# A query-softmax attention stage: score banks used in place, evacuations and masks on ScalarE, reciprocals in PSUM

## The chip, the cores and the metric

The kernel runs on one NeuronCore of a Trainium2 chip. A core has TensorE (PE, with a weight-load side PEld), VectorE (DVE), ScalarE (ACT), GpSimd (POOL) and SyncE (SP, which issues the DMAs here). The metric is the device time of one execution in microseconds. The program is a four-layer network with a cross attention and a feed-forward block in each layer. The change touches the attention of the second layer (called L1, `query_softmax_attention`) and nothing else.

## The reference, cut to what matters

There are 32 batch entries ("samples" below), 56 queries and 1500 context rows of 128 features in each, 16 heads of 8 features. What the stage computes, written out for one sample:

```
q = xn @ Wq + bq                         # 56 x 128
k = ctx @ Wk + bk                        # 1500 x 128
v = ctx @ Wv + bv                        # 1500 x 128
s[h] = k[:, h] @ q[:, h].T / sqrt(8)     # 1500 x 56 for each of 16 heads
p[h] = softmax over the 56 QUERIES of s[h]      # each context row is normalised by itself
out[h] = p[h].T @ v[:, h]                # 56 x 8
```

The softmax runs along the queries, so a tile of context rows is complete by itself: its top and its sum need no other tile.

## The kernel before, in words

**Tiles.** A sample's 1500 context rows are 12 tiles of 125 (`NT = 12`, `KT = 125`). One tile is called an item, `s`, and a step of the loop over tiles is called slot `t` (0 to 11). There are 32 x 12 = 384 items. `over_pairs` runs the samples in pairs; all engines run the same loop in order, tied by semaphores (`reach`).

**An item on each engine.** The engines work on different items in one slot:
- TensorE, slot of item `s`: the scores of item `s` (four f16 matmuls of 224 columns into two PSUM banks, `TOP_BANK`, 16 heads x 56 queries); then `subtract` for item `s-1`: in two other banks (`SUB_BANK`) it writes minus the top of each head through an identity (`identh`, `ntop`, 448 columns) and adds the same scores to it a second time; then at most one side product; then `output` for item `s-5`.
- VectorE: the tops of item `s` (`ntop`, L892), then `normalise` for item `s-3`: the last sum `z` (L868), its reciprocal `rz` (L870) and the scaled values `vz` (L873).
- ScalarE: the exponentials of item `s-1` (L790), 896 columns out of `SUB_BANK`.
- GpSimd: three folds of the exponentials of an item, 448, 224 and 112 columns (L841, L844, L848), so that VectorE has only 7 columns a head left to sum.

**What waits for what.** `subtract` of an item waits until the exponentials of the item before it have left `SUB_BANK`. `normalise(s-3)` waits for the last fold of item `s-3`. The engines are otherwise strictly in order.

**Side work for the next sample** (`Front`). Keys are made in three products of 500 columns (slots 1, 3, 5: `ITEM_AT`), values in three products of four matmuls (slots 7, 9, 11), all through one PSUM bank. ScalarE writes the high f16 part of a key piece (`key_hi`, L608), VectorE the low part (`key_lo`, L615) and the values with their bias (`value`, L644). After the third low part SyncE issues 16 small DMAs (`stack`, L582) that lay the key parts out as `ks`; the first scores of the next sample wait for them (`stacked`). GpSimd makes the masked queries `qx` (L437) in slot 1, and masks the output of the finished sample (`mask`, L824) after ScalarE has copied it out (L798); VectorE adds it up (L881) and stores it (L884).

The lines the argument touches most are the two waits of `subtract` and the waits ahead of the last fold and of `vz`; they stand in the printed code.

Of the kernel before, what the change touches and what calls it, by code (L numbers as in the profile page):

```python
# [14 lines left out]
F16 = mybir.dt.float16  # L15
# [7 lines left out]
D = 128  # L23
# [5 lines left out]
KT = 125  # L29
# [512 lines left out]
class Front:  # L542
# [4 lines left out]

    ITEMS = 6  # L550

    def __init__(self, nc, sb, sem, weights, bank, bv_columns, keys_by_pool):
        self.nc, self.bank, self.weights = nc, bank, weights
# [4 lines left out]
        self.v = [sb(f"v{i}", [KT, NT, D]) for i in range(2)]  # L558
        self.weights_in = sem("weights_in")
# [3 lines left out]
        self.whole = [sb(f"k{i}", [D, LK]) for i in range(2)] if keys_by_pool else None  # L563
        self.paired = sem("k_paired")
        self.ready, self.hi_done, self.free = sem("side_ready"), sem("khi_done"), sem("side_free")
# [7 lines left out]

    def stack(self, sp, k, j):

        if self.whole:
            reach(sp, self.paired, k, 6, 3 * (j + 1))
        else:
            reach(sp, self.free, k, 2 * self.ITEMS, self.ITEMS * j + 3)
# [8 lines left out]
    def product(self, pe, k, j, i):  # L588

        nc = self.nc  # L590
        if i == 0:
            pe.wait_ge(self.ctxT_in[j], (k + 1) * 16)
        reach(pe, self.free, k, 2 * self.ITEMS, self.ITEMS * j + i)
        if i < 3:
            nc.tensor.matmul(self.bank[:, 0:500], self.wk[:], self.ctxT[j][:, i * 500:(i + 1) * 500],
                             start=True, stop=True).then_inc(self.ready, 1)
        else:
            for n in range(4):
                t = 4 * (i - 3) + n
                last = nc.tensor.matmul(self.bank[0:KT, n * D:(n + 1) * D],  # L600
                                        self.ctxT[j][:, t * KT:(t + 1) * KT], self.wv[:], start=True, stop=True)
            last.then_inc(self.ready, 1)

    def key_hi(self, act, k, j, i):
# [3 lines left out]
        self.nc.scalar.activation(self.k[j][0][:, i * 500:(i + 1) * 500], self.bank[:, 0:500], ACT.Identity,  # L608
                                  bias=self.bk[:]).then_inc(self.hi_done, 1)

    def key_lo(self, dve, k, j, i):

        reach(dve, self.hi_done, k, 6, 3 * j + i + 1)
        s = slice(i * 500, (i + 1) * 500)
        self.nc.vector.scalar_tensor_tensor(self.k[j][1][:, s], self.bank[:, 0:500], self.bk[:], self.k[j][0][:, s],  # L615
                                            ALU.add, ALU.subtract).then_inc(self.free, 1)

    def whole_key(self, act, k, j, i):
        reach(act, self.ready, k, 2 * self.ITEMS, self.ITEMS * j + i + 1)
        if not (isinstance(k, int) and k == 0):  # L620
            reach(act, self.paired, k - 1, 6, 3 * (j + 1))
        self.nc.scalar.activation(self.whole[j][:, i * 500:(i + 1) * 500], self.bank[:, 0:500], ACT.Identity,
                                  bias=self.bk[:]).then_inc(self.free, 1)

    def key_pair(self, pool, k, j, i, ones):
        reach(pool, self.free, k, 2 * self.ITEMS, self.ITEMS * j + i + 1)
        if not (isinstance(k, int) and k == 0):
            self.stacked(pool, k - 1, j)
        s = slice(i * 500, (i + 1) * 500)
        whole, hi, lo = self.whole[j][:, s], self.k[j][0][:, s], self.k[j][1][:, s]  # L630
        self.nc.gpsimd.tensor_tensor(hi, whole, ones[:, 0:1].broadcast_to([D, 500]), ALU.mult).then_inc(self.hi_done, 1)
        reach(pool, self.hi_done, k, 6, 3 * j + i + 1)
        self.nc.gpsimd.tensor_tensor(lo, whole, hi, ALU.subtract).then_inc(self.paired, 1)

    def plain_value(self, act, k, j, i):
        reach(act, self.ready, k, 2 * self.ITEMS, self.ITEMS * j + i + 1)
        t = 4 * (i - 3)
        self.nc.scalar.activation(self.v[j][:, t:t + 4, :].rearrange("p t n -> p (t n)"), self.bank[0:KT, :],
                                  ACT.Copy).then_inc(self.free, 1)

    def value(self, dve, k, j, i):
        reach(dve, self.ready, k, 2 * self.ITEMS, self.ITEMS * j + i + 1)
        t = 4 * (i - 3)
        self.nc.vector.tensor_tensor(  # L644
            self.v[j][:, t:t + 4, :], self.bank[0:KT, :].rearrange("p (t n) -> p t n", t=4),
            self.bv[0:KT, :].unsqueeze(1).broadcast_to([KT, 4, D]), ALU.add).then_inc(self.free, 1)
# [7 lines left out]
def query_softmax_attention(ph, name, xnT, ctxT_d, stack, attnT, query_weights, proj, scale, ident, own, psum):  # L654
# [9 lines left out]
    with ExitStack() as ctx:  # L664
        sb = lambda n, s, dt=F32: ctx.enter_context(nc.sbuf_tensor(f"{name}_{n}", s, dt))
        sem = lambda n: ph.semaphore(f"{name}_{n}")
        front = Front(nc, sb, sem, proj, psum[:, 6, :], D, False)
# [3 lines left out]
        ox, own_ox, attn = sb("ox", [D, GH, LQ]), sb("own_ox", [D, GH, LQ]), sb("attn", [D, LQ])  # L671
# [7 lines left out]
        rz = [sb(f"rz{i}", [KT, H]) for i in range(2)]  # L679
        (ident_done, s_ready, top_done, sub_ready, exp_done, half_done, quarter_done, tree_done,  # L680
         z_done, rz_done, vz_done, o_ready, o_done, qx_done, own_done, picked,
# [3 lines left out]
             "own_done", "picked", "attn_done"))  # L685

        ITEM_AT = {1: 0, 3: 1, 5: 2, 7: 3, 9: 4, 11: 5}
        TOP_BANK, SUB_BANK = 0, 2
# [24 lines left out]
        def _(pe):  # L713
            q.products(pe)
            pe.wait_ge(front.weights_in, 64)
            for i in range(6):
                front.product(pe, 0, 0, i)
            pe.wait_ge(ident_done, 1)
# [6 lines left out]
            def subtract(k, s):  # L725
# [4 lines left out]
                reach(pe, exp_done, k, 2 * NT, s)  # L730
# [2328 lines left out]
```

## Time and profile before

| what | value |
|---|---|
| median of the runs | 4578.38 us (3 runs, 4573.85 to 4582.45) |
| the profiled execution's own time | 4585.01 us |
| its span, first to last instruction | 4583.2 us |
| mean granted clock of TensorE | 0.929 |
| PE / DVE / ACT / POOL busy, share of the span | 85% / 65% / 46% / 42% |
| the stage of the change, first tops to last fold | about 652 to 1615 us |

The whole-span shares mix stages with different limits; in the 40 slices of the page the stage of the change is slices 6 to 14, where PE, DVE and POOL all read 9 tenths. How to read the rows further down: a row of the timeline has start, duration, engine and line, the operation with what it writes and reads, how many were merged into it, and in brackets the idle time before it with its releaser. The mean of a group is in ns.

### The profile page before, as it was taken

The page shows a single profiled execution, that of the slowest core. Times are in us where ns is not written, and L with a number is a line of the kernel's source. Part 1 is how long each engine was busy: PE and PEld are TensorE (multiplying, and loading weights), DVE is VectorE, ACT ScalarE, POOL GpSimd, SP SyncE. Part 2 cuts the span into 40 slices and gives each one's busy share as a digit, 9 for nine tenths or more (in the row PEclk, how much of TensorE's full clock was granted, in tenths as well). Part 3 has the DMA queues.
Part 4 walks back from the last instruction along what each step waited for, and adds up shares of the span by engine and source line. Part 5 has one row for each costly group of instructions (what it writes and reads, how often), then busy time and mean ns, then how long its engine had stood idle before and what let it go on. Part 6 is the DMA issues. An engine that isn't in the chain of part 4 may idle for free. (4 is left out here: it accounts for less than half of the span.)

```text
span 4583.2 us, 105468 instructions
## 1 busy us (share of the span) xinstructions
PE 3902.5 (85%) x37118; PEld 2740.0 (60%) x37118; DVE 2998.1 (65%) x5889; ACT 2096.9 (46%) x4037; POOL 1905.2 (42%) x1887
## 2 busy tenths in 40 slices
PE   7775769999999937879999999999977999999857
PEld 4553545555655516648777777777843555555536
DVE  1114449999999963358777777777826767777653
ACT  1112324444444433336566565665613665666533
POOL 0002639999999954222222322323202333333243
PEclk8887979999999969989999999999988999999979
DMA  4553133223332210151111111111132222222211
GB/s 115 142 138 105 38 86 80 71 73 80 80 80 71 64 53 25 34 195 62 66 52 63 66 62 66 59 55 66 35 138 66 80 68 76 75 76 75 63 55 51
DMA packets 223932, 344.36 MB, mean 75 GB/s; under 512 B 25987, under 2 KB 156800, under 8 KB 222882
## 3 DMA queue, kind: packets, MB, share of 16 engines
q1 hardware_dynamic: 216934, 326.46, 24.7%
q0 software_dynamic: 6720, 13.78, 1.1%
q8 instruction: 225, 3.69, 0.3%
q14 instruction: 53, 0.43, 0.0%
HBM read 210.09 MB, written 40.83 MB: 55 GB/s over the span
## 5 line engine op out<-in xcount | busy, mean ns | idle before, releaser
L1235 ACT ACTIVATE a_pThi<-psum 125x512 f16<-125x512 f32 x672 | 380.8, 601 | 508.8 <-PE psum L1116 508.8
L790 ACT ACTIVATE a_p<-psum 125x896 f32<-125x896 f32 x384 | 352.3, 917 | 556.0 <-PE psum L722 556.0
L722 PE MATMUL psum<-a_qx,a_ks 128*125 128x224 f16 x3072 | 503.4, 265 | 78.3 <-DVE a_ntop L892 73.3
L1799 DVE TENSOR_REDUCE a_tops<-psum 112x2 f32<-112x1000 f32 x384 | 444.1, 1196 | 173.2 <-PE psum L1566 173.2
L1337 DVE TENSOR_REDUCE a_tops<-psum 128x1 f32<-128x500 f32 x672 | 437.0, 679 | 174.2 <-PE psum L1103 174.2
L722 PEld LDWEIGHTS psum<-a_qx,a_ks 128*125 128x125 f16 x3072 | 358.0, 136 | 270.8 <-DVE a_ntop L892 167.0
L1103 PE MATMUL psum<-a_cThi,a_qx 128*128 128x500 f16 x1344 | 444.4, 386 | 74.2 <-issue 70.5
L1134 PE MATMUL psum<-a_vhi,a_pThi 125*128 125x128 f16 x2688 | 474.3, 219 | 0.4 <-DVE a_a L1318 0.4
L1134 PE MATMUL psum<-a_vhi,a_pTlo 125*128 125x128 f16 x2688 | 472.7, 219 | 0.0
L1134 PE MATMUL psum<-a_vlo,a_pThi 125*128 125x128 f16 x2688 | 472.4, 219 | 0.0
L1695 ACT ACTIVATE a_p<-psum 125x448 f32<-125x448 f32 x768 | 375.7, 541 | 164.0 <-PE psum L1603 159.3
L841 POOL TENSOR_TENSOR a_f<-a_p 125x448 f32<-125x448 f32 x384 | 441.4, 1150 | 17.7 <-ACT a_p L790 15.1
L892 DVE TENSOR_REDUCE a_ntop<-psum 125x16 bf16<-125x896 f32 x384 | 415.5, 1082 | 23.8 <-PE psum L722 23.4
L1286 DVE TENSOR_TENSOR a_pTlo<-psum,a_pThi 125x512 f16<-125x512 f32 x672 | 422.7, 684 | 1.0 <-ACT a_pThi L1235 0.4
L1251 ACT ACTIVATE a_p<-psum,a_shift 128x1000 f32<-128x1000 f32 x448 | 393.8, 893 | 19.2 <-DVE a_shift L1347 19.2
L1116 PE MATMUL psum<-ident,a_p 128*125 128x128 f32 x2688 | 383.5, 280 | 0.0
L1116 PEld LDWEIGHTS psum<-ident,a_p 128*125 128x125 f32 x2688 | 352.8, 191 | 33.1 <-issue 3.5
L1051 POOL TENSOR_TENSOR a_cThi<-a_ctxT,ones 128x1500 f16<-128x1500 f32 x32 | 86.0, 2686 | 631.1 <-PE psum L1103 560.2
L1731 POOL TENSOR_TENSOR a_khi<-a_k,ones 128x500 f16<-128x500 f32 x96 | 97.9, 1020 | 518.5 <-ACT a_k L1673 518.5
L733 PE MATMUL psum<-a_ntop,a_ident 125*125 125x448 bf16 x768 | 273.4, 356 | 4.5 <-ACT a_p L790 0.6
L1134 PEld LDWEIGHTS psum<-a_vlo,a_pThi 125*128 125x128 f16 x2688 | 263.4, 98 | 5.1
L1134 PEld LDWEIGHTS psum<-a_vhi,a_pThi 125*128 125x128 f16 x2688 | 262.4, 98 | 0.6 <-issue 0.6
(371 smaller groups left out, 8633.5 us busy)
## 6 DMA issues: line engine op xcount, KB each, us to landing
a_ctxT<-in_ctxT SPq DMA_DIRECT2D x96, 750.0 KB, 4.3
a_ks<-a_khi SPq DMA_DIRECT2D x512, 93.8 KB, 2.1
a_ks<-a_klo SPq DMA_DIRECT2D x384, 93.8 KB, 2.1
sa_ctxT<-in_ctxT SPq DMA_DIRECT2D x32, 750.0 KB, 15.1
sa_cx<-in_ctx SPq DMA_DIRECT2D x32, 750.0 KB
a_cx<-in_ctx SPq DMA_DIRECT2D x32, 750.0 KB
qx_scratch<-a_stage SPq DMA_DIRECT2D x4, 3584.0 KB, 11.2
a_qx<-qx_scratch SPq DMA_DIRECT2D x32, 448.0 KB, 3.6
```

The costliest lines, as they stand in the source:

```text
L722: return nc.tensor.matmul(out[:, g % 2 * GQ:(g % 2 + 1) * GQ], front.ks[j][:, g, t * KT:(t + 1) * KT], qx[j][:, g, :], **flags)
L841: nc.gpsimd.tensor_tensor(f28[s % 2][:], pt[:, :, 0:28], pt[:, :, 28:56], ALU.add).then_inc(half_done, 1)
L892: nc.vector.tensor_reduce(ntop[s % 2][:].rearrange("p (a h) -> p a h", a=2), psum[0:KT, TOP_BANK:TOP_BANK + 2, 0:HALF].rearrange("p a (h q ...
L1103: last = nc.tensor.matmul(psum[:, m, 0:500], qx[j][:, q, r * 128:(r + 1) * 128], cT[j][c][:, keys], start=n == 0, stop=n == 2)
L1116: last = nc.tensor.transpose(psum[0:KT, T_BANK + i, m * D:(m + 1) * D], p[s % 2][:, t * KT:(t + 1) * KT], ident[:])
L1134: last = nc.tensor.matmul(psum[:, O_BANK, 0:c.stop - c.start], pT[s % 2][x][:, t, :], vs[j][y][:, t, c], start=t == 0 and n == 0, stop=t = ...
L1235: nc.scalar.activation(pT[s % 2][0][:, 4 * i:4 * i + 4, :].rearrange("p t n -> p (t n)"), psum[0:KT, T_BANK + i, :], ACT.Copy).then_inc(hi ...
L1251: nc.scalar.activation(p[s % 2][:].rearrange("p (a n) -> p a n", a=3)[:, at:to, :], psum[:, at:to, 0:500], ACT.Exp, bias=shift[:, s:s + 1] ...
L1286: nc.vector.tensor_tensor(pT[s % 2][1][:, t, :], psum[0:KT, T_BANK + i, :].rearrange("p (t n) -> p t n", t=4), pT[s % 2][0][:, t, :], ALU. ...
L1337: nc.vector.tensor_reduce(tops[:, s, m:m + 1], psum[:, m, 0:500], AX.X, ALU.max).then_inc(tops_done, 1)
L1695: nc.scalar.activation(p[s % NP][:, 2 * a:2 * a + 2, :].rearrange("p g n -> p (g n)"), bank(n)[0:KT, 0:HALVES], ACT.Exp, scale=scale).then ...
L1799: nc.vector.tensor_reduce(tops[0:QTOP, 2 * half:2 * half + 2, i, m], psum[0:QTOP, pair_at(n):pair_at(n) + 2, 0:500], AX.X, ALU.max).then_i ...
```

## The change

The change does the following, all in the L1 attention:
1. **Scores in place.** Item `s` has its own pair of banks, `2 * (s % 2)` and the next. The scores stay there; `subtract` adds the negated tops onto them (two matmuls of 448 columns) and no longer repeats the four score matmuls. The scores of item `s` wait for the exponentials of item `s-2` (`exp_done`), in place of the tops of item `s-1`; `subtract` no longer waits for exponentials.
2. **GpSimd does the three folds alone.** `queries` and `mask` leave it. ScalarE makes the masked queries in four activations with a per-partition scale (one each in slots 1 to 4) and masks the output in four activations while copying it out of PSUM, in slot 4.
3. **ScalarE evacuates all side products.** The low key part comes from PSUM after TensorE has subtracted the high part there (`rest`, a 500-column f16 matmul with minus the identity, slots 2, 4, 6); the value bias is put there ahead of the value products by a 512-column matmul; the values are then a plain copy on ScalarE. Two banks (6 and 7) alternate. The third low key part is written in slot 6 where it was in slot 5.
4. **Reciprocals in PSUM.** `rz` lies in bank 5, so `vz` reads one operand from SBUF and one from PSUM.

The core of the diff:

```diff
     def product(self, pe, k, j, i):
+        bank = self.banks[i % 2]
-        reach(pe, self.free, k, 2 * self.ITEMS, self.ITEMS * j + i)
+        reach(pe, self.free, k, 2 * self.ITEMS, self.ITEMS * j + i - 1)
...
+            nc.tensor.matmul(bank[0:KT, :], self.share[:, 0:KT], self.bias[:].unsqueeze(1).broadcast_to([D, 4, D]),
+                             start=True, stop=False, skip_group_check=True)
...
-    def key_lo(self, dve, k, j, i):
-        reach(dve, self.hi_done, k, 6, 3 * j + i + 1)
...
+    def rest(self, pe, k, j, i):
+        reach(pe, self.hi_done, k, 6, 3 * j + i + 1)
+        self.nc.tensor.matmul(self.banks[i % 2][:, 0:500], self.minus[:], self.k[j][0][:, i * 500:(i + 1) * 500],
+                              start=False, stop=True, skip_group_check=True).then_inc(self.rest_ready, 1)
+    def key_lo(self, act, k, j, i):
+        reach(act, self.rest_ready, k, 6, 3 * j + i + 1)
+        self.nc.scalar.activation(self.k[j][1][:, i * 500:(i + 1) * 500], self.banks[i % 2][:, 0:500], ACT.Identity,
                                   bias=self.bk[:]).then_inc(self.free, 1)
...
-        rz = [sb(f"rz{i}", [KT, H]) for i in range(2)]
+        rz = [psum[0:KT, 5, H * i:H * (i + 1)] for i in range(2)]
...
         ITEM_AT = {1: 0, 3: 1, 5: 2, 7: 3, 9: 4, 11: 5}
-        TOP_BANK, SUB_BANK = 0, 2
+        REST_AT = {2: 0, 4: 1, 6: 2}
...
                 reach(pe, top_done, k, 2 * NT, s + 1)
-                reach(pe, exp_done, k, 2 * NT, s)
                 for a in range(2):
-                    out = psum[0:KT, SUB_BANK + a, :]
-                    nc.tensor.matmul(out[:, 0:HALF], identh[:],
-                                     ntop[s % 2][:, 8 * a:8 * a + 8].unsqueeze(2).broadcast_to([KT, 8, LQ]),
-                                     start=True, stop=False)
-                    for g in range(2):
-                        last = score(out, j, t, 2 * a + g, start=False, stop=g == 1)
+                    last = nc.tensor.matmul(psum[0:KT, 2 * (s % 2) + a, 0:HALF], identh[:],
+                                            ntop[s % 2][:, 8 * a:8 * a + 8].unsqueeze(2).broadcast_to([KT, 8, LQ]),
+                                            start=False, stop=True, skip_group_check=True)
...
-                        reach(pe, top_done, k, 2 * NT, s)
+                        reach(pe, exp_done, k, 2 * NT, s - 1)
...
+                        if t in REST_AT and not last_sample:
+                            front.rest(pe, *after(k, j), REST_AT[t])
...
+            def queries(k, j, g):
+                own_queries = nc.scalar.activation(qx[j][:, :, g * LQ:(g + 1) * LQ],
+                                                   stack[:, :, bass.ds((2 * k + j) * LQ, LQ)], ACT.Identity,
+                                                   scale=own[:, g:g + 1])
...
+                for h in range(GH):
+                    last = nc.scalar.activation(own_ox[:, h, :], psum[:, 4, h * LQ:(h + 1) * LQ], ACT.Identity,
+                                                scale=own[:, h:h + 1])
...
-                        if t in ITEM_AT and ITEM_AT[t] < 3 and not last_sample:
-                            front.key_hi(act, *after(k, j), ITEM_AT[t])
+                        if 1 <= t <= GH and not last_sample:
+                            queries(*after(k, j), t - 1)
+                        if t in REST_AT and not last_sample:
+                            front.key_lo(act, *after(k, j), REST_AT[t])
+                        if t in ITEM_AT and not last_sample:
+                            if ITEM_AT[t] < 3:
+                                front.key_hi(act, *after(k, j), ITEM_AT[t])
+                            else:
+                                reach(act, vz_done, k, 2 * NT, NT * j)
+                                front.value(act, *after(k, j), ITEM_AT[t])
...
-                        if t == LAG and not first:
-                            mask(k, j)
-                        if t == 1 and not last_sample:
-                            queries(*after(k, j))
```

TensorE's order in slots 6 and 7 of the first sample, before. `a_qx,a_ks` are scores, `a_ntop` the negated tops, `a_wv` a value product, `a_p,a_vz` the output.

```order
L722 MATMUL psum<-a_qx,a_ks 125x224 x4
L733 MATMUL psum<-a_ntop,a_ident 125x448
L722 MATMUL psum<-a_qx,a_ks 125x224 x2
L733 MATMUL psum<-a_ntop,a_ident 125x448
L722 MATMUL psum<-a_qx,a_ks 125x224 x2
L748 MATMUL psum<-a_p,a_vz 32x224 x4
L722 MATMUL psum<-a_qx,a_ks 125x224 x4
L733 MATMUL psum<-a_ntop,a_ident 125x448
L722 MATMUL psum<-a_qx,a_ks 125x224 x2
L733 MATMUL psum<-a_ntop,a_ident 125x448
L722 MATMUL psum<-a_qx,a_ks 125x224 x2
L600 MATMUL psum<-a_wv,a_ctxT 125x128 x4
```

The same two slots in the changed kernel, with `a_khi,a_minus` the `rest` matmul and `a_bv_pair,a_share` the value bias:

```order
L716 MATMUL psum<-a_qx,a_ks 125x224 x4
L725 MATMUL psum<-a_ntop,a_ident 125x448 x2
L624 MATMUL psum<-a_khi,a_minus 128x500
L738 MATMUL psum<-a_p,a_vz 32x224 x4
L716 MATMUL psum<-a_qx,a_ks 125x224 x4
L725 MATMUL psum<-a_ntop,a_ident 125x448 x2
L605 MATMUL psum<-a_bv_pair,a_share 125x512
L609 MATMUL psum<-a_wv,a_ctxT 125x128 x4
L738 MATMUL psum<-a_p,a_vz 32x224 x4
```

The four repeated scores are gone from each slot, and slot 6 has gained the third `rest`, which stands ahead of that slot's output.

ScalarE's order around slot 4 of the second sample, before: exponentials, the output copied out (`a_ox`), exponentials, the third high key part.

```order
L790 ACTIVATE a_p<-psum 125x896
L798 ACTIVATE a_ox<-psum 128x224
L790 ACTIVATE a_p<-psum 125x896
L608 ACTIVATE a_khi<-psum,a_bk 128x500
L790 ACTIVATE a_p<-psum 125x896 x6
```

In the changed kernel, from slot 4 to slot 7:

```order
L798 ACTIVATE a_p<-psum 125x896
L807 ACTIVATE a_own_ox<-psum,own 128x56 x4
L784 ACTIVATE a_qx<-stack,own 128x4x56
L630 ACTIVATE a_klo<-psum,a_bk 128x500
L798 ACTIVATE a_p<-psum 125x896
L618 ACTIVATE a_khi<-psum,a_bk 128x500
L798 ACTIVATE a_p<-psum 125x896
L630 ACTIVATE a_klo<-psum,a_bk 128x500
L798 ACTIVATE a_p<-psum 125x896
L636 ACTIVATE a_v<-psum 125x512
```

Slot 4 now has six more activations between two exponentials where it had one, and the third low key part stands behind the exponentials of slot 6.

## Rows read from the trace of the kernel before

**Rows 1.** Busy time by engine, steady stretch (window, length, busy, PEclk, DMA share, GB/s).

```profile
700.00:1500.00 800.00, 737.62 (x6553) 476.67 (x6551) 735.62 (x1492) 347.36 (x424) 746.53 (x1012) 1.00 0.30 78
```

**Rows 2.** Timeline of GpSimd: two successive first folds.

```profile
1587.00 1.13 POOL L841 TENSOR_TENSOR a_f<-a_p 125x448 f32<-125x448 f32 x1
...
1589.28 1.14 POOL L841 TENSOR_TENSOR a_f<-a_p 125x448 f32<-125x448 f32 x1
```

**Rows 3.** By line, stage of the change: count, ns min/median/max, first and last start.

```profile
L437 POOL TENSOR_TENSOR a_qx<-stack,own x31: 1678/1680/1684, 659.0 to 1561.6; 128x896 f16<-128x896 f32 x28, 128x896 f16<-128x896 f16 x3
...
L824 POOL TENSOR_TENSOR a_own_ox<-a_ox,own x31: 557/607/612, 700.4 to 1600.8; 128x224 f32<-128x224 f32 x31
...
L873 DVE TENSOR_TENSOR a_vz<-a_v,a_rz x382: 291/320/1719, 662.2 to 1613.5; 125x128 f32<-125x128 f32 x191
...
L644 DVE TENSOR_TENSOR a_v<-psum,a_bv x93: 675/677/693, 673.4 to 1584.2; 125x512 f32<-125x512 f32 x93
```

**Rows 4.** Groups by line, 700 to 1500 us: VectorE's per-item work.

```profile
L892 DVE TENSOR_REDUCE a_ntop<-psum 125x16 bf16<-125x896 f32 x319 | 345.1, 1082 | 14.4 <-PE psum L722 14.4
...
L868 DVE TENSOR_REDUCE a_z<-a_f 125x16 f32<-125x112 f32 x319 | 81.8, 257 | 0.0
L870 DVE RECIPROCAL a_rz<-a_z 125x16 f32<-125x16 f32 x320 | 81.0, 253 | 11.1
```

**Rows 5.** Timeline in the last sample, without side work: subtract and exponentials.

```profile
1590.11 0.92 ACT L790 ACTIVATE a_p<-psum 125x896 f32<-125x896 f32 x1 [1.13 <-PE psum L722]
...
1591.17 0.37 PE L733 MATMUL psum<-a_ntop,a_ident 125*125 125x448 bf16 x1
...
1592.16 0.92 ACT L790 ACTIVATE a_p<-psum 125x896 f32<-125x896 f32 x1 [1.13 <-PE psum L722]
```

**Rows 6.** Timeline of TensorE: slots 0, 1 and 11 of one sample.

```profile
1013.17 0.60 PE L722 MATMUL psum<-a_qx,a_ks 128*125 128x224 f16 x4
1013.61 0.35 PE L733 MATMUL psum<-a_ntop,a_ident 125*125 125x448 bf16 x1
1013.80 0.35 PE L722 MATMUL psum<-a_qx,a_ks 128*125 128x224 f16 x2
...
1016.51 1.01 PE L595 MATMUL psum<-a_ctxT,a_wk 128*128 128x500 f32 x2
1017.45 0.58 PE L748 MATMUL psum<-a_p,a_vz 125*32 125x224 f32 x8
...
1041.94 1.05 PE L600 MATMUL psum<-a_wv,a_ctxT 128*125 128x128 f32 x8
1042.92 0.59 PE L748 MATMUL psum<-a_p,a_vz 125*32 125x224 f32 x8
1043.44 0.60 PE L722 MATMUL psum<-a_qx,a_ks 128*125 128x224 f16 x4
```

**Rows 7.** The third low key part, SyncE's 16 issues, and their landing time.

```profile
1028.81 0.74 DVE L615 SCALAR_TENSOR_TENSOR a_klo<-psum,a_bk,a_khi 128x500 f16<-128x500 f32 x1
...
1029.58 4.96 SPq L582 DMA_DIRECT2D a_ks<-a_khi  x8
1034.58 5.03 SPq L582 DMA_DIRECT2D a_ks<-a_klo  x8
...
DMA to landing us min/median/max: 2.0/2.1/3.6
```

**Rows 8.** Groups by line, whole program: ScalarE rows of other sizes and sources.

```profile
L608 ACT ACTIVATE a_khi<-psum,a_bk 128x500 f16<-128x500 f32 x96 | 64.9, 676 | 8.2 <-PE psum L595 7.9
...
L145 ACT ACTIVATE n_sq<-n_cen 128x448 f32<-128x448 f32 x32 | 18.5, 577 | 156.3 <-DVE n_cen L154 156.3
L798 ACT ACTIVATE a_ox<-psum 128x224 f32<-128x224 f32 x32 | 11.2, 351 | 6.6 <-PE psum L748 6.6
```

**Rows 9.** A stretch at a lower granted clock, and scores at the stage's start.

```profile
1700.00:2000.00 300.00, 223.35 (x1895) 172.36 (x1896) 126.12 (x182) 91.39 (x174) 109.04 (x80) 0.86 0.17 39
...
653.24 1.01 PE L722 MATMUL psum<-a_qx,a_ks 128*125 128x224 f16 x4 [1.18 <-DVE a_ntop L892]
```

More of the change, by code:

```diff
@@ L550, with __init__ @@
     ITEMS = 6
-    def __init__(self, nc, sb, sem, weights, bank, bv_columns, keys_by_pool):
-        self.nc, self.bank, self.weights = nc, bank, weights
+    def __init__(self, nc, sb, sem, weights, psum, bv_columns):
+        self.nc, self.weights = nc, weights
+        self.banks = [psum[:, 6 + i, :] for i in range(2)]
         self.wk, self.wv, self.bk, self.bv = sb("wk", [D, D]), sb("wv", [D, D]), sb("bk", [D, 1]), sb("bv", [D, bv_columns])
@@ L558, in __init__ @@
         self.v = [sb(f"v{i}", [KT, NT, D]) for i in range(2)]
+        self.bias, self.share, self.minus = (sb(n, [D, D], F16) for n in ("bv_pair", "share", "minus"))
+        self.const_done = sem("const_done")
         self.weights_in = sem("weights_in")
@@ L561, in __init__ @@
         self.ks_in = [sem(f"ks_in{i}") for i in range(2)]
-        self.whole = [sb(f"k{i}", [D, LK]) for i in range(2)] if keys_by_pool else None
-        self.paired = sem("k_paired")
-        self.ready, self.hi_done, self.free = sem("side_ready"), sem("khi_done"), sem("side_free")
+        self.ready, self.hi_done, self.rest_ready, self.free = map(
+            sem, ("side_ready", "khi_done", "rest_ready", "side_free"))
     def load_weights(self, sp):
@@ L572, in load_weights, with constants @@
         sp.dma_start(self.bv[:], bv_d.broadcast_to([D, self.bv.shape[1]])).then_inc(self.weights_in, 16)
+    def constants(self, dve, ident):
+        half = D // 2
+        self.nc.vector.memset(self.share[:], 1.0 / half).then_inc(self.const_done, 1)
+        self.nc.vector.tensor_scalar(self.minus[:], ident[:], -1.0, None, ALU.mult).then_inc(self.const_done, 1)
+        dve.wait_ge(self.weights_in, 64)
+        self.nc.vector.tensor_copy(self.bias[:], self.bv[:]).then_inc(self.const_done, 1)
+        dve.wait_ge(self.const_done, 3)
+        self.nc.vector.tensor_tensor(self.bias[half:D, :], self.bv[half:D, :], self.bias[half:D, :],
+                                     ALU.subtract).then_inc(self.const_done, 1)
     def stack(self, sp, k, j):
[L576 to L579, printed above, removed]
+        reach(sp, self.free, k, 2 * self.ITEMS, self.ITEMS * j + 3)
         for term in range(TERMS):
@@ L636, in plain_value, with value @@
+    def value(self, act, k, j, i):
         reach(act, self.ready, k, 2 * self.ITEMS, self.ITEMS * j + i + 1)
         t = 4 * (i - 3)
-        self.nc.scalar.activation(self.v[j][:, t:t + 4, :].rearrange("p t n -> p (t n)"), self.bank[0:KT, :],
+        self.nc.scalar.activation(self.v[j][:, t:t + 4, :].rearrange("p t n -> p (t n)"), self.banks[i % 2][0:KT, :],
                                   ACT.Copy).then_inc(self.free, 1)
[L641 to L646, printed above, removed]
@@ L714, in _ @@
             q.products(pe)
+            pe.wait_ge(front.const_done, 4)
             pe.wait_ge(front.weights_in, 64)
@@ L717, in _ @@
                 front.product(pe, 0, 0, i)
+                if i < 3:
+                    front.rest(pe, 0, 0, i)
             pe.wait_ge(ident_done, 1)
@@ L783, in _ @@
                 front.key_hi(act, 0, 0, i)
+                front.key_lo(act, 0, 0, i)
+            for i in range(3, 6):
+                front.value(act, 0, 0, i)
+            q.wait_stacked(act)
+            def queries(k, j, g):
+                own_queries = nc.scalar.activation(qx[j][:, :, g * LQ:(g + 1) * LQ],
+                                                   stack[:, :, bass.ds((2 * k + j) * LQ, LQ)], ACT.Identity,
+                                                   scale=own[:, g:g + 1])
+                if g == GH - 1:
+                    own_queries.then_inc(qx_done, 1)
+            for g in range(GH):
+                queries(0, 0, g)
             def exponentials(k, s):
@@ L850, in _ @@
             over_pairs(pool, step)
-            mask(NPAIR, 0)
         @block.vector
@@ L855, in _ @@
             nc.vector.tensor_copy(identh[:], ident[0:KT, 0:KT]).then_inc(ident_done, 1)
+            front.constants(dve, ident)
             q.lo(dve)
-            dve.wait_ge(front.weights_in, 64)
-            for i in range(3):
-                front.key_lo(dve, 0, 0, i)
-            for i in range(3, 6):
-                front.value(dve, 0, 0, i)
             def normalise(k, s):
@@ L899, in step @@
                             attention(k, j)
-                        if t in ITEM_AT and not last_sample:
-                            item = ITEM_AT[t]
-                            (front.key_lo if item < 3 else front.value)(dve, *after(k, j), item)
             over_pairs(dve, step)
```

90 lines of the change are left out of this document (31 added, 59 removed).

## The prediction

> **What bounds the kernel now.** I read first the busy time of each engine over the steady part of the stage. GpSimd is busy 746.5 of 800 us, TensorE 737.6, VectorE 735.6, ScalarE 347.4, with the clock at 1.00 [rows 1]: three engines look full. To see which one is, I read the rows of each by item. The masked queries come once a sample, and 31 of them start from 659.0 to 1561.6 us [rows 3], so a sample takes 902.6 / 30 = **30.09 us**, 2.51 a slot, and 32 samples 963 us. GpSimd's first folds follow each other by 2.28 us where nothing else runs on it (1587.00 to 1589.28) [rows 2]. Twelve items make 27.36; the queries (1.68) and the mask (0.61) [rows 3] make 29.65. The missing 0.44 lies in folds stretched by VectorE: 30.09 - 2.29 = 27.80 is 2.32 an item. So GpSimd is never idle and sets the sample; the others wait for it, or beside it.
>
> The stretching shows best from the other side. `vz`, whose two operands are both in SBUF, takes 291 ns at best, 320 in the median and 1719 at worst, just above the length of the queries on GpSimd; `value`, with one operand in PSUM and four times the elements, stays within 675 to 693 [rows 3]. The Trainium skill (SBUF — State Buffer, "Who interferes with whom") says that a VectorE instruction with two SBUF inputs and a GpSimd one that reads SBUF exclude each other, whichever comes first, and one with a single SBUF input does not. By that rule, the trace agrees, `rz` in PSUM frees both.
>
> **Part by part, GpSimd.** The queries (1.68) and the mask (0.61) go: -2.29 a sample. With `vz` no longer in its way an item falls from 2.32 to 2.28: -0.44. GpSimd's floor is 12 x 2.28 = 27.36. If the reciprocals in PSUM brought nothing, it would be 12 x 2.32 = 27.84. Nothing in the diff makes a fold itself shorter.
>
> **VectorE.** It loses three low key parts (0.74 each [rows 7]) and three values (0.68). An item costs it 1.08 + 0.26 + 0.25 [rows 4] + `vz`. A `vz` with one PSUM operand is not in the trace. The nearest rows are its own 0.29 and, four times larger, `value` with 0.68; I take 0.29, the same elements. That is 1.88 an item, 22.6 a sample, plus the attention's sum and store (under 1): idle for several us. At the far end, 0.68, it would be 27.2 plus that 1, a sample of 28.2.
>
> **TensorE.** From the scores to the first subtraction 0.44, one 448-column matmul to the next 0.19, a key product 0.94 (1016.51 to 1017.45), a value product 0.98, an output 0.52 [rows 6]. Now: scores 0.44, two negated tops 0.38, output 0.52, so 1.34 in a bare slot; key slots 2.28; value slots 1.34 + 0.98 + 0.22 for the bias matmul (512 columns at the 0.19 for 448) = 2.54; `rest` slots 1.34 + 0.21. Over a sample about 12 x 1.34 + 3 x 0.94 + 3 x 0.98 + 3 x 0.43 = 23.1 us, under GpSimd.
>
> **The wait for the exponentials.** The diff takes the wait from `subtract` and puts one ahead of the scores. The last sample shows the old one alone: exponentials start at 1590.11 and again at 1592.16, 2.05 apart, and TensorE restarts 0.14 after their end (1591.03 to 1591.17) [rows 5]. The new loop is: 0.14, scores 0.44, first tops 0.19, second tops to their end 0.35 [rows 6], 0.04 to the exponentials (what three spacings of 0.2 and an end of 0.35 leave of the 0.99 from 1591.17 to 1592.16), exponentials 0.92 = **2.08**. So the four matmuls saved gain nothing on this loop, since the scores now stand inside it. A slot is the longer of 2.08 and TensorE's own work. Queued behind the waiting scores are the negated tops, the side product and the output; ScalarE waits for the tops.
>
> **ScalarE** gets the queries, mask, low keys and values. Its prices: 224 columns copied 0.351, 500 with a bias 0.676 [rows 8], 896 in 0.92 [rows 5]. That is 0.84 ns a column, so a 56-column copy is 0.21 and the 500 one would be 0.583: the bias adds 0.09. A scale read from memory isn't in the trace; I take the same 0.09. A 56-column mask piece is then 0.21 to 0.30, and a query piece 0.351 + 0.09 + 0.04 (a 448-column activation out of SBUF takes 0.577 [rows 8], where the slope gives 0.54) = 0.48. Total: 12 x 0.92 + 4 x 0.30 + 4 x 0.48 + 6 x 0.68 + 3 x 0.59 = 20 us a sample, enough room on average. Not in slot 4, though: 0.92 + four mask pieces (0.84 to 1.20) + 0.48 + 0.68 = 2.9 to 3.3 us against 2.08. With neighbours overlapping a little I take 2.7, so the exponentials of slot 5 come 0.6 late and slot 5 becomes 2.88. Slots 1 and 3 (0.92 + 0.48 + 0.68 = 2.08 in 2.28) and slot 2 (2.08 in 2.08) just fit. Here the Trainium skill (ScalarE: Activation LUTs, "What ACT_TABLE_LOAD costs") gives about 93 ns for a pointer operand and about 93 ns of overlap between neighbours. The first is the 0.09 of the key row; by both, slot 5 would be 0.6 to 0.7 late.
>
> TensorE with ScalarE is then 3 x 2.08 (0, 2, 4) + 2 x 2.28 (1, 3) + 2.88 (5) = 13.68, and for slots 6 to 11 3 x 2.08 + 3 x 2.54 = 13.86: **27.54** a sample.
>
> **The copies of the keys.** They are what speaks most against the sum stopping at GpSimd. Before, the third low part ends at 1029.55, SyncE starts at 1029.58 and ends its 16th issue at 1039.61, having begun it 0.6 earlier; 2.1 later it has landed: about 1041.1 [rows 7]. The next sample's scores start at 1043.44 [rows 6], so 2.3 us are spare. With 0.1 for the start, 11.65 us pass from the low part to the scores. The change moves the third low part from slot 5 to slot 6, behind `rest` and that slot's exponentials: 0.44 + 0.19 + 0.35 + 0.04 + 0.92 + 0.68 = 2.62 after the slot starts, or 2.5 with the overlap. The loop is 13.68 + 2.5 + 11.65 = **27.85**; slots 6 to 11 alone are 13.86 against 14.15, so the scores of slot 0 now wait some 0.3 us for the copies. None of the 16 issues or their sizes changes, nor does the order of SyncE's queue; the load of the next context stands behind them as before.
>
> **The sum.** Three loops lie close: 27.36, 27.54, 27.85. GpSimd trails the exponentials by up to three items, since `normalise(s-3)` is what waits, and a late slot of 0.6 is absorbed; so the longest loop counts. 30.09 - 27.85 = 2.24, times 32 = 72 us. The stage's start I cost at nothing: the first scores wait until 651 for the copies of the first keys, and the longer row of work on ScalarE ends before them; if that cover were gone it would be 1 to 3 us. The end trades a mask on GpSimd (0.61) for 0.85 on ScalarE. 4585.0 - 72 = 4513 for the profiled execution; that lies 6.6 above the median of the runs, so **4507 us**.
>
> **Rivals.**
> 1. GpSimd alone bounds it: slot 4 is shorter than I think or the copies start earlier. 27.36: 32 x 2.73 = 87 less, 4491. For it: the folds' rows are the surest. Against: it needs two loops to come out shorter by 0.2 and 0.5.
> 2. ScalarE's turn is longer: each new wait and each of the four query pieces with its register arithmetic costs 0.1 more, or a mask piece 0.4. Slots 1 to 5 lie on the loop, so it grows by 0.6 to 1.5 to 28.4 to 29.3: 4525 to 4553. For it: slot 2 fits without any margin. VectorE with `vz` at 0.68 ends at 28.2, near it.
> 3. The PSUM reciprocals don't do what they say and folds stay at 2.32: floor 27.84, the same as the copies' loop, so the time would be 4507 too. It shows only in the rows.
> 4. Slower: the clock. TensorE's own work loses 12 x 0.38 and gains 1.3, from 26.4 to 23.1 of each sample, and it waits once a slot. In another stage, busy 223 of 300 us, the granted clock is 0.86, and at half clock, 1.2 GHz, the first scores take 1.01 us against 0.60 [rows 6, 9]. At half clock a sample would need 46.2 us. A share f of samples spent so costs 18.4 f each, which eats the gain of 2.24 at f = 12%; at 20% the time is 4507 + 118 = 4625. Against it: 23.1 of 27.85 is 83% of issue, the waits are 0.7 us at most, and the clock was 1.00 throughout the steady part [rows 1]. The Trainium skill (TensorE: Matmul & The Clock Gate, "HAM oscillation — how this bites in real kernels") describes a loop whose waits throttle it each time round.
>
> **How the numbers follow.** Forecast, 4498 to 4520: 0.5. Rival 1, 4486 to 4498: 0.17. Rival 2, 4520 to 4555: 0.25. Slower by the clock, or by a wait I haven't found: 0.05; the rest, 0.03, ends near the old time. A range of 4486 to 4542 leaves out the clock and the upper third of rival 2, and holds some 0.85. A measurement of this kernel can tell about 0.2% (9 us) from no change. Faster by more than that: 0.93; within it: 0.02; slower: 0.05.
>
> **What the changed profile would show.** Right: query starts 27.7 to 28.0 us apart; first folds 2.27 to 2.28 apart; `vz` with no values near 1.7; in slot 0 a wait of the scores for a `ks` copy; TensorE waiting for exponentials ahead of scores in bare slots. Wrong: folds at 2.32 (the port), a sample at 27.4 with no wait for copies (rival 1), idle GpSimd beside a gap in the exponentials after slot 4 (rival 2), a granted clock under 1.00 in the stage (rival 4). It would be wrong as a whole if accumulating onto banks already read were slower than 0.19 a matmul, or if mask or query pieces cost twice their price.

## The result and the profile after

The changed kernel takes 4427.66 us (median of 4 runs, 4417.03 to 4431.40) against 4577.1 (4 runs, 4573.85 to 4582.45): a ratio of 0.9669, 95% interval 0.9649 to 0.9688. That is 149 us less, twice the 72 that the prediction gave and below its range of 4486 to 4542. The direction was right, the size wrong. All medians in this document are of executions in the chip's fast state; one of e1's four (5112.59 us, mean granted clock 0.722) fell in a slower state and is left out.

The first question is where. The page of the kernel after, its span and its instruction queue:

```profile
span 4427.0 us, 102634 instructions
...
q8 instruction: 106, 1.74, 0.2%
```

The span has lost 156 us (4583.2 to 4427.0). By line, with the first and last start, two groups split it. First folds of the second layer, before and after:

```profile
L841 POOL TENSOR_TENSOR a_f<-a_p x384: 1123/1136/1236, 656.8 to 1615.1; 125x448 f32<-125x448 f32 x192
```

```profile
L838 POOL TENSOR_TENSOR a_f<-a_p x384: 1127/1133/1144, 654.3 to 1538.4; 125x448 f32<-125x448 f32 x192
```

From 958.3 to 884.1 us: **74 us** in the stage that was changed. Over 383 intervals that is 30.02 and 27.70 us a sample. The forecast had 27.85, and 72 us. Now the exponentials of the *third* layer's attention, whose source is word for word the same in both kernels, before and after:

```profile
L1251 ACT ACTIVATE a_p<-psum,a_shift x448: 669/890/1101, 2052.3 to 3335.3; 128x1000 f32<-128x1000 f32 x75, 128x500 f32<-128x500 f32 x75
```

```profile
L1241 ACT ACTIVATE a_p<-psum,a_shift x448: 669/892/1100, 1975.7 to 3179.1; 128x1000 f32<-128x1000 f32 x75, 128x500 f32<-128x500 f32 x75
```

From 1283.0 to 1203.4 us: **80 us** in a stage that the change doesn't touch. The two make 154 of the 156.

What happens there shows in the busy time of 1000 us from inside that loop, before and after (columns as in [rows 1]):

```profile
2200.00:3200.00 1000.00, 944.44 (x9904) 765.31 (x9903) 768.55 (x1880) 593.39 (x1366) 300.69 (x99) 0.97 0.19 62
```

```profile
2122.00:3122.00 1000.00, 1000.00 (x10757) 820.46 (x10755) 833.09 (x2039) 644.03 (x1486) 329.07 (x108) 1.00 0.19 64
```

TensorE runs the same loop without a gap after, and with gaps and a lower clock before. In the timeline of the kernel before, the same kind of matmul ahead of a turn of the loop, then the turn from one pass to the next, and the busy time and clock just behind the gap:

```profile
2194.66 0.37 PE L1103 MATMUL psum<-a_cThi,a_qx 128*128 128x500 f16 x1
2194.87 0.37 PE L1103 MATMUL psum<-a_cTlo,a_qx 128*128 128x500 f16 x1
...
2199.93 0.28 PE L1145 MATMUL psum<-ident,a_a 128*128 128x128 f32 x1
2204.49 0.59 PE L1103 MATMUL psum<-a_cThi,a_qx 128*128 128x500 f16 x1 [4.28 <-issue]
2204.88 0.63 PE L1103 MATMUL psum<-a_cTlo,a_qx 128*128 128x500 f16 x1
2205.30 1.04 PE L1103 MATMUL psum<-a_cThi,a_qx 128*128 128x500 f16 x2
...
2204.40:2208.00 3.60, 3.51 (x9) 1.40 (x10) 1.36 (x2) 0.00 (x0) 0.00 (x0) 0.53 0.38 111
```

TensorE waits 4.28 us for "issue", nothing that the profile shows, and then its 500-column matmuls start 0.42 apart, twice the 0.21 of the same line ahead of the gap (2194.66 to 2194.87). The granted clock is 0.53 there: half clock, 1.2 GHz. The program runs the samples in 16 pairs; the first and the last pair have code of their own, so the loop has 14 passes and turns back 13 times. Such a gap stands at each of the 13 turns, 3.8 to 5.2 us, together:

```profile
PE psum L1103 <- issue: 55.6, 13, 5.2
```

That is 4.3 a turn, of the 6.1 a turn that 80 us make. The other 1.8 fits the slow matmuls, by an estimate from the rows: nine of 500 columns start between 2204.49 and 2208.06, 3.6 us where nine at 0.21 would take 1.9. In the kernel after there is no gap in the loop. The DMA view of the same two stretches, instruction queue alone, before and after:

```profile
q8 instruction: 111, 1.82, 0.8%
```

```profile
q8 instruction: 2, 0.03, 0.0%
```

Over the whole programs it is 225 packets against 106, so before, each of the 13 turns fetched some nine packets of instructions, and after, none. The page of the kernel before shows its 225 packets, and the prediction doesn't use them.

**In the changed stage** the rows that answer to [rows 1], [rows 3] and [rows 7]. Busy time, then the waits of the same stretch:

```profile
700.00:1400.00 700.00, 615.23 (x5164) 345.74 (x5162) 579.39 (x1264) 463.23 (x731) 644.43 (x911) 1.00 0.32 85
```

```profile
PEld psum L716 <- ACT a_p L798: 156.3, 217, 1.0
...
PE psum L716 <- ACT a_p L798: 66.2, 176, 0.6
...
PE psum L716 <- DMA a_ks<-a_klo: 17.4, 26, 1.4
...
POOL a_f L838 <- ACT a_p L798: 6.0, 15, 1.0
```

`vz`:

```profile
L866 DVE TENSOR_TENSOR a_vz<-a_v,psum x384: 286/287/290, 659.3 to 1541.4; 125x128 f32<-125x128 f32 x192
```

The timeline from slot 4 to slot 0 of the next sample, TensorE's scores alone:

```profile
993.64 0.60 PE L716 MATMUL psum<-a_qx,a_ks 128*125 128x224 f16 x4
995.70 0.60 PE L716 MATMUL psum<-a_qx,a_ks 128*125 128x224 f16 x4 [0.36 <-ACT a_p L798]
998.24 0.60 PE L716 MATMUL psum<-a_qx,a_ks 128*125 128x224 f16 x4 [0.20 <-ACT a_p L798]
1000.22 0.60 PE L716 MATMUL psum<-a_qx,a_ks 128*125 128x224 f16 x4 [0.28 <-ACT a_p L798]
1002.74 0.60 PE L716 MATMUL psum<-a_qx,a_ks 128*125 128x224 f16 x4
...
1009.26 0.60 PE L716 MATMUL psum<-a_qx,a_ks 128*125 128x224 f16 x4 [0.49 <-ACT a_p L798]
1012.62 0.57 PE L716 MATMUL psum<-a_qx,a_ks 128*125 128x224 f16 x4 [0.77 <-DMA a_ks<-a_klo]
```

and the copies of the same sample:

```profile
1000.07 0.67 ACT L630 ACTIVATE a_klo<-psum,a_bk 128x500 f16<-128x500 f32 x1
...
1000.76 4.96 SPq L588 DMA_DIRECT2D a_ks<-a_khi  x8
...
1005.76 5.02 SPq L588 DMA_DIRECT2D a_ks<-a_klo  x8
```

The clock is 1.00, GpSimd is busy 92%, the scores wait for exponentials in the slots without a product, and in slot 0 they wait for the key copies, 0.67 us on average in each of 26 samples. The limits lie near each other: in 700 us GpSimd waits only 6.0 us for exponentials, and the copies' wait is 17.4.

### The profile page after: what moved, and what is told of

Same layout as the page of the kernel before. It is cut to its first block and busy times, and to the rows that moved or that the text cites. A ratio compares the mean times of both kernels' runs of the same rounds, so it can differ in the third digit from the quotient of the medians.

```text
span 4427.0 us, 102634 instructions
## 1 busy us (share of the span) xinstructions
PE 3760.2 (85%) x35774; PEld 2587.6 (58%) x35774; DVE 2843.4 (64%) x5701; ACT 2265.3 (51%) x4453; POOL 1823.3 (41%) x1823
## 5 line engine op out<-in xcount | busy, mean ns | idle before, releaser
L1093 PE MATMUL psum<-a_cThi,a_qx 128*128 128x500 f16 x1344 | 432.2, 376 | 18.9 <-issue 15.2
L716 PE MATMUL psum<-a_qx,a_ks 128*125 128x224 f16 x1536 | 229.9, 273 | 120.9 <-ACT a_p L798 86.7
L716 PEld LDWEIGHTS psum<-a_qx,a_ks 128*125 128x125 f16 x1536 | 147.9, 136 | 276.7 <-ACT a_p L798 202.7
L1124 PEld LDWEIGHTS psum<-a_vhi,a_pTlo 125*128 125x128 f16 x2688 | 262.0, 97 | 0.0
```

The lines of the kernel that those rows point to most:

```text
L716: return nc.tensor.matmul(out[:, g % 2 * GQ:(g % 2 + 1) * GQ], front.ks[j][:, g, t * KT:(t + 1) * KT], qx[j][:, g, :], **flags)
L1093: last = nc.tensor.matmul(psum[:, m, 0:500], qx[j][:, q, r * 128:(r + 1) * 128], cT[j][c][:, keys], start=n == 0, stop=n == 2)
L1124: last = nc.tensor.matmul(psum[:, O_BANK, 0:c.stop - c.start], pT[s % 2][x][:, t, :], vs[j][y][:, t, c], start=t == 0 and n == 0, stop=t = ...
```

## The experiments

Theory P: the 80 us in the third layer come from where its loop lies in TensorE's instruction stream. Rival C: from something else in the change (buffers, memory, transfers). For the changed stage the theory is the prediction's: three loops near each other, and the rivals are in each expectation. A sample is read as 12/383 of the time from the first to the last first fold.
**e1, the kernel before with its code shifted.**

```diff
+            if name == "n4b":
+                for i in range(100):
+                    nc.tensor.matmul(psum[0:32, 7, 0:8], PADDING[0][:, 0, 0:32], PADDING[0][:, 1, 0:8], start=True, stop=True)
...
             pe.wait_ge(rooted, 1)
```

> The kernel before, with 100 tiny matmuls (32x8, 200 instructions in TensorE's stream) put where TensorE idles in the norm ahead of the third layer's attention; their outputs are read by nobody. Theory P (placement of the code): in the kernel before, TensorE stands idle 3.8 to 5.3 us with no releaser once in each of the 13 passes of that attention's loop, and 136 instruction packets are fetched there against 18 in the changed kernel; 200 more instructions put the loop where the changed kernel has it (modulo 256), so the idle goes and the time falls by about 78 us, to 4500, with the second layer's attention as before (30.0 us a sample). Rival C (something that the change itself does speeds up the third layer, memory or buffers): no fall, 4577 to 4580.

Measured: 4499.69 us, ratio 0.9819 (0.9794 to 0.9844). The third layer's exponentials, 1000 us of that stage, and the queue in the whole program:

```profile
L1259 ACT ACTIVATE a_p<-psum,a_shift x448: 668/892/1100, 2047.5 to 3251.2; 128x1000 f32<-128x1000 f32 x75, 128x500 f32<-128x500 f32 x75
...
2122.00:3122.00 1000.00, 1000.00 (x10769) 821.22 (x10768) 833.94 (x2043) 644.39 (x1485) 325.72 (x107) 1.00 0.19 65
...
q8 instruction: 109, 1.79, 0.2%
```

The gaps are gone: from the first to the last exponentials it is 1203.7 us where it was 1283.0, and the second layer still takes 29.99 us a sample. A hundred matmuls whose output nobody reads make this kernel 83 us faster than the 4582.3 of the kernel before in that comparison.

**e2, the changed kernel with its code shifted**, the same lines with 28 in place of 100.

> The changed kernel with 28 such tiny matmuls (56 instructions) at the same place, which puts the loop of the third layer's attention where the kernel before has it (modulo 256 instructions). Theory P: the idle comes back in each of the 13 passes, 4428 + 78 = about 4505, with the second layer's attention unchanged at 27.7 us a sample. Rival C: 4428.

Measured: 4503.44 us. The second layer is unchanged at 27.71 a sample, and the gaps are back; the third layer's exponentials, the waits of TensorE there, and the queue:

```profile
L1249 ACT ACTIVATE a_p<-psum,a_shift x448: 668/888/1099, 1974.8 to 3260.4; 128x1000 f32<-128x1000 f32 x75, 128x500 f32<-128x500 f32 x75
...
PE psum L1101 <- issue: 53.8, 13, 4.6
...
q8 instruction: 223, 3.65, 0.3%
```

The third layer's stage is 1285.6 us, 82 more than in the changed kernel. With e1 this settles it: 79 to 82 us of the stage (76 to 83 by the medians) belong to the position, whatever the attention of the second layer does. Rival C falls. That the added matmuls themselves have no such effect shows below, where 23 of them leave the time of the kernel before as it was, and 102 that of the changed kernel.

**e3, reciprocals in PSUM alone**, on the kernel before.

```diff
-        rz = [sb(f"rz{i}", [KT, H]) for i in range(2)]
+        rz = [psum[0:KT, 5, H * i:H * (i + 1)] for i in range(2)]
...
```

> The kernel before with the reciprocals in PSUM and nothing else. Theory: VectorE's two-operand read from SBUF stretches the folds; without it first folds follow each other by 2.28 where they took 2.33, vz never takes 1.7 us, and a sample falls from 30.02 to about 29.6: 12 to 16 us less, 4563. Rival: the folds are stretched by other accesses and stay at 2.33: 4577.

Measured: 4564.53 us, ratio 0.9965 (0.9953 to 0.9976). `vz` and the first folds:

```profile
L873 DVE TENSOR_TENSOR a_vz<-a_v,psum x384: 286/287/291, 657.1 to 1595.3; 125x128 f32<-125x128 f32 x192
...
L841 POOL TENSOR_TENSOR a_f<-a_p x384: 1127/1134/1145, 652.2 to 1592.4; 125x448 f32<-125x448 f32 x192
```

The longest fold falls from 1236 to 1145 ns and the longest `vz` from 1719 to 291; a sample is 29.46, 0.57 less. That the folds carry it shows in their means from 700 to 1500 us, before and in e3:

```profile
L841 POOL TENSOR_TENSOR a_f<-a_p 125x448 f32<-125x448 f32 x320 | 368.2, 1151 | 2.4
L844 POOL TENSOR_TENSOR a_f<-a_f 125x224 f32<-125x224 f32 x319 | 192.7, 604 | 25.0
L848 POOL TENSOR_TENSOR a_f<-a_f 125x112 f32<-125x112 f32 x320 | 139.8, 437 | 26.2 <-POOL a_f L844 2.1
```

```profile
L841 POOL TENSOR_TENSOR a_f<-a_p 125x448 f32<-125x448 f32 x326 | 370.1, 1135 | 0.0
L844 POOL TENSOR_TENSOR a_f<-a_f 125x224 f32<-125x224 f32 x326 | 194.7, 597 | 25.5
L848 POOL TENSOR_TENSOR a_f<-a_f 125x112 f32<-125x112 f32 x325 | 139.1, 428 | 26.6 <-POOL a_f L844 2.2
```

The three together lose 32 ns an item, 0.38 us a sample; the mask on GpSimd loses another 0.05 (608 to 560 ns). The part of the change that moves two tiny tiles is worth 18 us by itself.

**e4, the changed kernel with the reciprocals in SBUF**, the same edit turned round.

> The changed kernel with the reciprocals back in SBUF. Theory: folds back to 2.32, GpSimd's floor 27.84 a sample, just above the 27.70 measured, so 5 to 12 us more, 4433 to 4440, and the folds are stretched. Rival (the copies' loop hides it): 27.70 stays, 4428.

Measured: 4434.75 us, a sample 27.92, 7 us more. `vz`, the first folds, and GpSimd's wait for exponentials (700 to 1500 us) in e4, and that wait in the changed kernel:

```profile
L866 DVE TENSOR_TENSOR a_vz<-a_v,a_rz x384: 291/773/1115, 658.7 to 1547.9; 125x128 f32<-125x128 f32 x192
...
L838 POOL TENSOR_TENSOR a_f<-a_p x384: 1122/1134/1246, 653.9 to 1544.9; 125x448 f32<-125x448 f32 x192
...
POOL a_f L838 <- ACT a_p L798: 11.6, 57, 0.5
```

```profile
POOL a_f L838 <- ACT a_p L798: 6.3, 16, 1.0
```

The median `vz` is now 773 ns, worse than the 320 of before, and it costs little: VectorE had room (busy 83% from 700 to 1400 us in the changed kernel, 95% in e4). The expected time came, but by another way than expected. Single folds are stretched (1246 ns at the longest against 1144), yet the means of the three folds add up to 2163 ns against 2161, 0.02 a sample and not the 0.5 of folds back at 2.32. GpSimd waits for exponentials 57 times instead of 16, and 0.19 a sample more, which is most of the 0.22. The rows point to VectorE's longer work as what makes them late: TensorE waits for the tops of VectorE 17.7 us in 700, and not at all in the changed kernel. So here the folds are hardly stretched, and it is `vz` that takes longer. The same edit is worth 0.57 a sample where GpSimd bounds alone and 0.22 where the copies bound as well.

**e5, high key parts copied as soon as they exist**, on the changed kernel.

```diff
-        reach(sp, self.free, k, 2 * self.ITEMS, self.ITEMS * j + 3)
         for term in range(TERMS):
+            if term == 0:
+                reach(sp, self.hi_done, k, 6, 3 * (j + 1))
+            if term == 2:
+                reach(sp, self.free, k, 2 * self.ITEMS, self.ITEMS * j + 3)
             for g in range(TERMS):
```

> The changed kernel, with SyncE issuing the eight copies of the high key parts as soon as these are written and only the eight of the low parts after the third low part. Theory (the copies of the keys set the sample): the scores of slot 0 wait no more (0.67 us in each of 27 samples in the changed kernel), the first folds of GpSimd are the bound, 12 x 2.28 = 27.35 a sample in place of 27.70: 11 us less, 4417. Rival (the copies were hidden, and ScalarE's late exponentials of slot 5 lose the time): 27.6 to 27.7, 4425 to 4428.

Measured: 4423.81 us, ratio to before 0.9659 (0.9644 to 0.9674). The first folds:

```profile
L841 POOL TENSOR_TENSOR a_f<-a_p x384: 1127/1133/1145, 654.2 to 1527.7; 125x448 f32<-125x448 f32 x192
```

A sample is 27.37, GpSimd's floor to a hundredth, and the waits for `ks` are gone from the view. So the copies' loop was the one that bound the changed kernel. The stage is 10.6 us shorter in the trace, as expected; the medians differ by 4 and not by 11, which these runs can't tell from nothing. Its median is the lowest of all the versions.

**e6, queries and mask back on GpSimd**, on the changed kernel: `spread_queries` and `mask` return to GpSimd's loop, ScalarE only copies `ox`.

```diff
-                        if 1 <= t <= GH and not last_sample:
-                            queries(*after(k, j), t - 1)
...
+            def queries(k, j):
+                reach(pool, sub_ready, k, 2 * NT, NT * (j - 1))
+                spread_queries(nc.gpsimd, qx[j][:], stack, own, 2 * k + j, qx_done)
...
```

> The changed kernel with queries and mask back on GpSimd, ScalarE only copying the output. Theory (GpSimd's own work is the bound of this stage): 12 x 2.28 + 1.68 + 0.61 - 0.1 = 29.5 a sample, 58 us more than the changed kernel, 4486; first folds 2.28 apart, 3.9 with the queries. Rival (the four repeated scores were the bound): 27.7 to 28.3, under 4450.

Measured: 4486.56 us, a sample 29.45 where e3 had 29.46. Where GpSimd keeps its extra work, parts 1 and 3 of the change bring nothing at all.

**e7, scores repeated in separate banks**, on the changed kernel, with the matmuls of e1 (61 of them) to keep the third layer's loop in place. It undoes part 1 whole: the repeated matmuls, the separate banks, and the waits that go with them.

```diff
+                reach(pe, exp_done, k, 2 * NT, s)
                 for a in range(2):
-                    last = nc.tensor.matmul(psum[0:KT, 2 * (s % 2) + a, 0:HALF], identh[:],
-                                            ntop[s % 2][:, 8 * a:8 * a + 8].unsqueeze(2).broadcast_to([KT, 8, LQ]),
-                                            start=False, stop=True, skip_group_check=True)
+                    out = psum[0:KT, SUB_BANK + a, :]
+                    nc.tensor.matmul(out[:, 0:HALF], identh[:],
+                                     ntop[s % 2][:, 8 * a:8 * a + 8].unsqueeze(2).broadcast_to([KT, 8, LQ]),
+                                     start=True, stop=False)
+                    for g in range(2):
+                        last = score(out, j, t, 2 * a + g, start=False, stop=g == 1)
...
```

> The changed kernel with the scores repeated in separate banks as before, all else as changed; 61 tiny matmuls in the norm ahead of the third layer keep that attention's loop where it was. Theory (the four matmuls are no part of a loop that counts): TensorE then has 23.1 + 12 x 0.47 = 28.7 us of its own a sample, so TensorE becomes the bound at 28.7 to 29.6 a sample, 32 to 61 us more, 4460 to 4489: in place is worth something only once GpSimd is freed. Rival (work on TensorE is hidden throughout): 27.7, 4428.

Measured: 4481.86 us, a sample 29.19, 1.49 more than the changed kernel. The third layer's stage is 1202.0 us there, as in the changed kernel.

```profile
700.00:1400.00 700.00, 690.94 (x6036) 445.13 (x6034) 544.07 (x1199) 440.26 (x695) 615.97 (x863) 1.00 0.30 79
```

TensorE is busy 99% and GpSimd only 88%: the bound has moved. By the stage in the traces, undoing part 2 (e6) costs 56 us and undoing part 1 (e7) costs 48, while all parts together bring 74. Of the 2.32 a sample, 0.57 is left without part 2, which is what the reciprocals bring alone, and 0.83 without part 1. So parts 1 and 2 need each other. The four matmuls by themselves, apart from the banks and the waits, were not undone alone.

**e8, e9, e10, other positions.** The lines of e1 with 23 on the kernel before, and with 14 and 102 on the changed kernel; one execution each.

> The kernel before with 23 tiny matmuls (46 instructions), which starts the third layer's loop at 0 modulo 256. If only a loop that begins at the right place in a block of 256 instructions is kept, and the stalls are a matter of how many blocks it touches, this start touches the fewest: no idle, instruction packets near 109, about 4500. If any shift off the old place cures it, the same; if the good places are a narrow band around 153, idle stays: 4578.

> The changed kernel with 14 tiny matmuls (28 instructions), third layer's loop starting at 181 modulo 256. So far a start at 153 or 154 has no idle, 209, 210 and 0 have it. If the good starts are a band that ends between 154 and 209, this tells on which side: no idle gives about 4428 and some 106 instruction packets, idle gives about 4505 and 223.

> The changed kernel with 102 tiny matmuls (204 instructions), third layer's loop starting at 101 modulo 256. If what counts is how many blocks of 256 instructions the loop of about 2050 touches, its good starts are a narrow band around 153, and this one idles: about 4505 and 223 instruction packets. If all starts from 0 to 153 were good but 0 itself, no idle: 4428.

| start of the loop modulo 256 | kernel | time, us | instruction packets |
|---|---|---|---|
| 0 | e8 | 4579.74 | 225 |
| 101 | e10 | 4433.44 | 107 |
| 153 | after | 4427.66 | 106 |
| 154 | e1 | 4499.69 | 109 |
| 181 | e9 | 4490.05 | 160 |
| 209 | e2 | 4503.44 | 223 |
| 210 | before | 4577.1 | 225 |

(e1, e8 and before have the old attention, the others the new one.) Waits of TensorE in e9's third layer:

```profile
PE psum L1101 <- issue: 34.0, 6, 5.8
```

The starts at 101, 153 and 154 are good, those at 209, 210 and 0 are bad, and at 181 six turns of 13 have a gap. The idea of e8, that a start at 0 would have no idle, fell. The narrow band that I expected in e10 isn't there: the good starts reach at least from 101 to 154. The packets go with the gaps in all seven, and each turn with a gap costs nine: (223 - 106) / 13 in e2, (160 - 106) / 6 in e9. The Trainium skill (Runtime: NRT & Kernel Launch, "Instruction fetch mechanics") says that TensorE's instruction memory holds 2048 instructions and is refilled in blocks of 256, and that a taken branch whose target lies outside the current window of two such blocks must wait until it is fetched. By that rule the bad starts agree in kind: the gap lies at the branch back, and nine blocks would be the whole loop of some 2050, fetched anew at each turn. The good starts don't agree, and the measurement decides: the same branch back over some 2050 instructions has no gap there, with 2 packets in 1000 us. Why 181 is half good, and where the good band starts, these runs leave open; they show no length of the loop other than this one.

## Why the prediction was wrong

- **The step that failed is the sum.** It took what lies outside the stage as fixed: 4585.0 - 72. The change takes 569 instructions out of TensorE's stream ahead of the third layer, and that moved a loop to a place where its 13 gaps of 3.8 to 5.2 us, and the slow matmuls behind each, don't arise: 80 us more, 6.1 a turn. That the shift helped this kernel is luck, and no merit of the change. e1 and e2 show it in both directions. None of the rivals had it. The page of the kernel before had signs of it: its instruction packets, and PE "issue" idle ahead of L1103, 70.5 us of it, of which 15.0 is one wait ahead of the stage that the changed kernel has too (15.2).
- **GpSimd bounds the kernel before, and the sample is 30 us: right.** e6 and e3 end at 29.45 and 29.46, the floor with queries and mask. The forecast gave this work 2.29 a sample; e6 less e5 is 2.08.
- **The port: right for the kernel before, and undersized.** 0.44 a sample was forecast, 0.57 measured (e3), 0.38 of it in the folds. The Trainium skill (SBUF — State Buffer, "Who interferes with whom") says that a VectorE instruction with two SBUF inputs contends with a GpSimd one that reads SBUF. By that rule, the traces agree: `vz` is never above 291 ns with one in PSUM (e3) and reaches 1719 (before) and 1115 (e4) with both in SBUF. Rival 3's floor of 27.84 is not what e4 shows: there the folds' means hardly change and VectorE loses the time.
- **A `vz` with one PSUM operand at 0.29: right**, 0.287. Nothing came of the far end, 0.68.
- **TensorE's and ScalarE's loop: too long by half a microsecond.** A slot without a product was 1.98 (998.24 to 1000.22) in place of 2.08. Slot 5 was 2.54 (995.70 to 998.24) in place of 2.88: a mask piece measured 0.310 and a query piece 0.472, near the upper end of their prices, but neighbours overlap more than I allowed: the four mask pieces took 0.89 together.
- **The copies as the longest loop: right**, and its nearness in part luck, with its parts off in opposite directions. Slots 0 to 5 took 13.32 in place of 13.68 (27.70 less the 14.38 from 998.24 to 1012.62), and the third low part was written 2.50 after its slot began, as forecast. From the third low part's end (1000.74) to the scores (1012.62) it was 11.88, forecast 11.65; the wait 0.67, forecast 0.3. A sample came out at 27.70 against 27.85. Rival 1 was what the kernel becomes when this loop is cut (e5), not what it was.
- **"The four matmuls saved gain nothing on this loop": right as said, misleading as a price.** They are off the exponentials' loop, but e7 shows part 1 as a whole worth 48 us of the stage once GpSimd is free. The forecast held this only in the line that takes TensorE's own work from 26.4 to 23.1 us a sample. In the traces TensorE is busy 27.7 us a sample before and 24.3 after, a fall of 3.3 as forecast.
- **The clock: right**, 1.00 in the stage. Where it did matter was the third layer, after each gap.

## What to carry to other kernels

Before costing an edit, look for large loops elsewhere whose engine waits for "issue" at the turn of a pass, and at the count of instruction packets: an edit that adds or drops instructions ahead of such a loop can switch its stalls on or off, and then the total mixes two causes, here 74 us of the edit's own and 80 of the shift. Whether this happens for loops of another length isn't shown here. Compare stages by the first and last start of one line, not by the total alone. And when several loops lie as close as here (27.4 to 27.7 us a sample), undoing one part of a change measures the next limit and not that part's share.

## What I had not expected of the hardware

This loop of about 2050 TensorE instructions costs 6.1 us more a turn when it starts at the wrong place in the stream, 4.3 us of it a gap at the branch back; the rest fits the matmuls at half clock after it. A copy of 128x56 that runs beside the folds went from a median of 405 to 920 ns with the change:

```profile
L884 DVE COPY attnT<-a_attn x32: 191/405/418, 702.9 to 1621.0; 128x56 f32 x28, 128x56 f32<-128x56 f32 x4
```

```profile
L877 DVE COPY attnT<-a_attn x32: 192/920/1097, 696.8 to 1544.3; 128x56 f32 x28, 128x56 f32<-128x56 f32 x4
```

It has one operand, and once a sample it still takes up to 0.9 us more than its shortest, with VectorE busy only 83%. That it waits for GpSimd is an inference from its length, near the 1.13 of a first fold; no run took it away, and what it costs isn't shown.
